# One order for the whole run on each engine, from eleven finer streams, and image 0's keys moved from ScalarE's queue

## The diff under test

The seven streams become eleven and one more for work done once: loads and embeddings, maxima turns, and shared-expert outputs have streams of their own, and each stream lists only the steps in which an engine has a part. Streams run image by image, with no periods; the last maximum of units 2 and 3 (`most`) is a step of VectorE's own. One string for each engine gives the order of its whole run. Inside an image half 0 comes before half 1 in every stream. Image 0's key transfers are issued by ScalarE, all others by SyncE; SyncE's wait for the zeroed stacks stands before image 0's queries alone, and the remaining weight loads stand first in SyncE's list. ScalarE writes the first keys before image 0's `turn1` step and rounds the forward weights directly after it. The fillers of the last image are gone; those of image 0 stay.

The order strings are shown by their first and last lines.

```diff
@@ the streams @@
-def image_of(st):
-
-    if st[0] in ("emb", "stat1", "turn1", "ztl", "q", "k", "v", "queries", "keys"):
-        return 2
...
+def streams(i):
+
+    def front(half):
+        return [("stat1", half), ("turn1", half), ("ztl", half), ("q", half), ("k", half), ("v", half)]
+
+    def behind(half):
+        return [("to", half, 0), ("to", half, 1), ("ant", half), ("oproj", half), ("stat2", half),
+                ("z2t", half), ("gates", half)] + [("route", half, part) for part in range(5)] + [("counts", half)]
+
+    scores, weighing, forward = [], [], []
+    for u in range(NU):
+        scores += [("score", s) for s in range(UNIT_S0[u], UNIT_S[u])] + ([("most", u)] if u >= 2 else [])
     for k in range(NP_):
         weighing.append(("weigh", k))
         if k in UNIT_LAST:
             weighing.append(("take", UNIT_LAST.index(k)))
-    def front(half):
-        return [("emb", half), ("stat1", half), ("turn1", half), ("ztl", half), ("q", half), ("k", half), ("v", half)]
-
-    def behind(half):
-        return [("to", half, 0), ("to", half, 1), ("ant", half), ("oproj", half), ("stat2", half),
-                ("z2t", half), ("gates", half)] + [("route", half, part) for part in range(5)] + [("counts", half)]
-
-    middle = (behind(1) + [("shared", 1), ("turn", 2)] + behind(0) + [("turn", 3)] + front(0) + [("shared", 0)] + front(1) +
-              [("turn", 0), ("turn", 1)])
-    if n == -2:
-        first = front(0) + front(1)
-        first.remove(("emb", 1))
-        first.insert(first.index(("turn1", 0)), ("emb", 1))
-        middle = first + [("turn", 0), ("turn", 1)]
-    forward, combine = [], []
-    for half in (1, 0):
+    for half in range(2):
         for q in range(4 * half, 4 * half + 4):
             forward += [("in", q, 0), ("in", q, 1)] + ([("hid", q - 1)] if q % 4 in (1, 2) else [])
         forward += [("expert", t, g) for t in range(HT * half, HT * half + HT) for g in range(GROUPS)]
-        combine += [("combine", t) for t in range(HT * half, HT * half + HT)]
-    moves = [(what, half, g) for half in range(2) for g in range(2) for what in ("queries", "keys")]
-    return {"s": pass1, "p": pass2, "w": weighing, "m": middle, "f": forward, "c": combine, "d": moves}
-
-
-
-
-FIRST = {
+    first = [("front_weights",), ("constants",), ("first_keys",), ("rest",)] if i == 0 else []
+    return {
+        "s": scores,
+        "p": [("prob", k, j) for k in range(NP_) for j in range(G4)],
+        "w": weighing,
+        "e": [("load", half) for half in range(2) if i] + [("emb", half) for half in range(2)],
+        "a": front(0) + front(1),
+        "t": [("turn", u) for u in range(NU)],
+        "b": behind(0) + behind(1),
+        "h": [("shared", half) for half in range(2)],
+        "f": ([("forward_weights",)] if i == 0 else []) + forward,
+        "c": [("combine", t) for t in range(TILES)],
+        "d": [(what, half, g) for half in range(2) for g in range(2) for what in ("queries", "keys")],
+        "i": first,
+    }
+
+
+def works(engine, i, st):
+
+    kind = st[0]
+    if kind == "keys":
+        return engine == ("sp" if i else "act")
+    if engine == "pe":
+        return kind in ("score", "prob", "weigh", "in", "expert") or kind in MISC
+    if engine == "dve":
+        return (kind in ("score", "most", "turn", "emb", "stat1", "turn1", "ztl", "q", "k", "v", "to", "oproj", "stat2",
+                         "z2t", "route", "in", "shared", "front_weights") or (kind == "expert" and st[2] == 1))
+    if engine == "act":
+        return (kind in ("turn1", "q", "k", "prob", "take", "ant", "z2t", "counts", "hid", "combine", "first_keys",
+                         "forward_weights") or (kind == "route" and st[2] == 1) or (kind == "in" and st[2] == 0)
+                or (kind == "expert" and st[2] == 0))
+    if engine == "pool":
+        return (kind in ("stat1", "v", "stat2", "z2t", "hid", "combine", "constants", "forward_weights")
+                or (kind == "prob" and st[1] in DIAG and st[2] == G4 - 1))
+    return (kind in ("load", "turn", "queries", "rest")
+            or (kind == "combine" and st[1] % HT == HT - 1))
+
+
+ORDER = {
     "pe": (
+        "eeaaaaeessssassssassssassssasstssssessssppassppsspassppwsstppspspwssppasppswsppspassppwsppswsspppspssppw"
+        "sppsasppwsswssbssbssbssasssssssssstssasspsspaspspbppswssppspswpspsappsswssppbspspssbspspftsppsfpspswwbss"
...
+        "sppfssppfspspfsspbsswwwsspphssppwbssppfssppfssppwppftpfpwppbppfppfwwppffppwpfpfppwppfppfppfppbwwpphppfpp"
+        "wppwppppppwwfbfbfbbfbbfffffffffbfhffffff"
     ),
...
     "act": (
+        "iafaaddaaaddppapppappppppppapppppppwppppppppppppawbaapppppppppppappppbppppfppbppbppfpfppppffppppppfppwpf"
...
     "sp": (
+        "ieeddeddetetddddtttddceddttddddtcdtedtcdddtedddtcdtdtecedddtdddtcdtdtecedddtdddtctddteddcetddddtdtcdtddc"
+        "tddddtddcttcddttccc"
     ),
...
-WEAVE = {
...
-def woven(weave, *periods):
-
-    joined = {}
-    for n in periods:
-        for name, stream in streams(n).items():
-            joined.setdefault(name, []).extend((n + image_of(st), st) for st in stream if 0 <= n + image_of(st) < B)
-    left = {name: iter(stream) for name, stream in joined.items()}
-    return [next(left[name]) for name in weave]
-
-
-
-
-
-PROGRAM = {}
-for engine in ("pe", "dve", "act", "pool", "sp"):
-    PROGRAM[engine] = woven(FIRST[engine], -2, -1)
-    for n in range(0, B - 2):
-        PROGRAM[engine] += woven(WEAVE[engine], n)
-    PROGRAM[engine] += woven(LAST[engine], B - 2, B - 1)
-
-
-LAST_FILL = {("expert", HT - 1, 1): 5, ("gates", 1): 6}
...
+def woven(engine):
+
+    left = {}
+    for i in range(B):
+        for name, steps in streams(i).items():
+            left.setdefault(name, []).extend((i, st) for st in steps if works(engine, i, st))
+    taken = {name: iter(steps) for name, steps in left.items()}
+    return [next(taken[name]) for name in ORDER[engine]]
+
+
+PROGRAM = {engine: woven(engine) for engine in ("pe", "dve", "act", "pool", "sp")}
...
@@ -417,6 +380,29 @@
 
             return ap.bitcast(F32)
 
+        def group_rows(part, w, odd, g):
+
+            first = odd * (P // 2) + g * (P // 4)
+            return words(part[first:first + P // 4, w, :])
+
+        def keys(eng, i, half, g):
+
+            if (i, half, g) == (0, 0, 0):
+                eng.wait_ge(first_keys_made, 1)
+            if (i, half, g) == (0, 1, 0) or (i, half, g) == (1, 0, 0):
+                eng.wait_ge(other_keys_made, 1)
+
+            eng.wait_ge(m_taken, after(i, "k", half))
+            if half and i:
+                eng.wait_ge(st_ready, ((i - 1) * NP_ + UNIT_LAST[2 + g] + 1) * G4)
+            elif i > 1:
+                eng.wait_ge(st_ready, ((i - 2) * NP_ + UNIT_LAST[2 + g] + 1) * G4)
+            for n, part in enumerate((qk_h, qk_l, qk_h)):
+                for odd in range(2):
+                    to = slice(odd * ODD + n * DH, odd * ODD + (n + 1) * DH)
+                    eng.dma_start(words(k_stack[to, 2 * g:2 * g + 2, key_place(i, half), :]),
+                                 group_rows(part, 1, odd, g)).then_inc(k_in[half][g], 16)
+
         block = ctx.enter_context(nc.Block())
 
         @block.sync
@@ -439,16 +425,11 @@
             load_x(0, 1)
             for dst, src in ((wv_sb, wv), (bv_sb, bv), (bo_sb, bo)):
                 sp.dma_start(dst[:], src).then_inc(wv_in, 16)
-            sp.wait_ge(queries_zeroed, 2)
-            sp.wait_ge(first_keys_made, 1)
-
-            def group_rows(part, w, odd, g):
-
-                first = odd * (P // 2) + g * (P // 4)
-                return words(part[first:first + P // 4, w, :])
 
             def queries(i, half, g):
 
+                if i == 0:
+                    sp.wait_ge(queries_zeroed, 2)
                 sp.wait_ge(m_taken, after(i, "q", half))
                 if i:
                     sp.wait_ge(st_ready, ((i - 1) * NP_ + UNIT_LAST[2 * half + g] + 1) * G4)
@@ -458,22 +439,6 @@
                         sp.dma_start(words(q_stack[to, half, g * G4 + odd:(g + 1) * G4:2, :]),
                                      group_rows(part, 0, odd, g)).then_inc(q_in[half][g], 16)
 
-            def keys(i, half, g):
-
-                if (i, half, g) == (0, 1, 0):
-                    sp.wait_ge(other_keys_made, 1)
-
-                sp.wait_ge(m_taken, after(i, "k", half))
-                if half and i:
-                    sp.wait_ge(st_ready, ((i - 1) * NP_ + UNIT_LAST[2 + g] + 1) * G4)
-                elif i > 1:
-                    sp.wait_ge(st_ready, ((i - 2) * NP_ + UNIT_LAST[2 + g] + 1) * G4)
-                for n, part in enumerate((qk_h, qk_l, qk_h)):
-                    for odd in range(2):
-                        to = slice(odd * ODD + n * DH, odd * ODD + (n + 1) * DH)
-                        sp.dma_start(words(k_stack[to, 2 * g:2 * g + 2, key_place(i, half), :]),
-                                     group_rows(part, 1, odd, g)).then_inc(k_in[half][g], 16)
-
             def maxima(i, u):
 
```

(145 more changed lines are left out.)

38 lines of the change are left out of this document (removed).

## What the kernel has to compute

```python
h = x.reshape(8, 1024, 29) @ W + pe                      # tokens
z = layernorm(h)
Q, K, V = z @ Wq + bq, z @ Wk + bk, z @ Wv + bv           # 8 heads x 16
attn = softmax((Q @ K.T + causal_mask) / 4)
h = h + (attn @ V) @ Wo + bo
z2 = layernorm(layernorm(h)) * ln_scale + ln_bias
shared = (silu(a) * b) @ shared_out_w.T + shared_out_b    # a, b = z2 @ shared_in_w.T
group = argmax(z2 @ group_gate_w.T + group_bias)          # 2 groups of 4 experts
p = softmax(expert logits of the group); top 2, renormalised
routed = sum_e comb[:, e] * (h_expert @ expert_out_weight[e].T) + counts @ expert_out_bias
h = h + shared + routed
```

## Where the time went without the edit

| | before |
|---|---|
| median of 3 runs | 1009.61 us (1009.12 to 1009.74) |
| profiled execution, its own time | 1010.49 us |
| its span | 1008.8 us |
| busy: TensorE (PE) | 967.3 us (96%) |
| busy: VectorE (DVE) | 764.5 us (76%) |
| busy: ScalarE (ACT) | 599.3 us (59%) |
| busy: GpSimd (POOL) | 327.7 us (32%) |
| granted TensorE clock, mean of the core | 0.995 |
| granted clock from 980 us to the end | 0.94 |
| filler matmuls, 0 to 100 us | 200 records, 32.6 us busy |
| filler matmuls, 860 us to the end | 22 records, 2.8 us busy |

### Profiler output for the unedited kernel

How to read it: one execution, slowest core, us unless ns; L and a number is a source line. 1 busy time by engine, 2 the same in 40 slices (tenths; PEclk the granted TensorE clock), 3 DMA queues, 4 the chain that set the end, 5 groups by cost and what they waited for, 6 DMA issues and landing times.

```text
span 1008.8 us, 17572 instructions
## 1 busy us (share of the span) xinstructions
PE 967.3 (96%) x5694; PEld 664.5 (66%) x5694; DVE 764.5 (76%) x2457; ACT 599.3 (59%) x1366; POOL 327.7 (32%) x472
## 2 busy tenths in 40 slices
PE   7799999999999999999999999999999999999986
PEld 7654566777667676776667666676667676575555
DVE  4598768885898858986789858987688858977233
ACT  3055655576664776567655776657654776646734
POOL 5015313224242234324142244324242242413324
PEclk9899999999999999999999999999999999999999
DMA  1410022001220021100220021200320021200000
GB/s 54 146 49 20 9 69 67 2 1 38 56 62 2 2 76 42 38 1 23 71 62 2 2 74 29 53 2 10 84 59 5 1 54 39 59 2 1 12 1 21
DMA packets 32666, 35.31 MB, mean 35 GB/s; under 512 B 8768, under 2 KB 19008, under 8 KB 32448
## 3 DMA queue, kind: packets, MB, share of 16 engines
q1 hardware_dynamic: 32288, 33.68, 12.7%
q10 hardware_dynamic: 288, 0.52, 0.1%
HBM read 4.28 MB, written 4.19 MB: 8 GB/s over the span
## 4 chain that ended last, share of the span: by engine, by line
PE 84%; DVE 7%; ACT 4%; issue 2%; SPq 1%; DMA 1%; POOL 0%; ACTq 0%; POOLq 0%; DVEq 0%
PE bank_p L605 15%; PE bank_s L579 14%; PE bank_w L623 13%; PE bank_f L707 6%; PE bank_f L708 6%; PE bank_f L709 6%; PE bank_f L514 3%; PE bank_m L673 3%; PE bank_f L516 3%; PE bank_f L515 3%; ACT pt L1061 2%; DVE mx_far L797 2%; PE bank_m L541 2%; PE bank_m L638 2%; PE bank_f L526 1%
## 5 line engine op out<-in xcount | busy, mean ns | idle before, releaser
L1061 ACT ACTIVATE pt<-bank_p 128x512 f32<-128x512 f32 (+3 forms) x768 | 352.7, 491 | 248.2 <-PE bank_p L605 243.6
L801 DVE CUSTOM_DVE_ANT_0 bank_s<-bank_s,causal 128x384 f32<-128x384 f32 (+3 forms) x512 | 244.8, 506 | 40.5 <-PE bank_s L579 34.5
L579 PE MATMUL bank_s<-k_stack,q_stack 112*128 112x512 f32 (+3 forms) x768 | 266.8, 377 | 7.7 <-DVE mx L801 2.4
L605 PE MATMUL bank_p<-q_stack,k_stack 128*128 128x512 f32 (+3 forms) x768 | 256.4, 375 | 9.8 <-ACT pt L1061 9.2
L1212 POOL TENSOR_SCALAR_AFFINE_SELECT pt<-pt 128x512 f32<-128x512 f32 x128 | 82.0, 641 | 386.9 <-ACT pt L1061 386.9
L579 PEld LDWEIGHTS bank_s<-k_stack,q_stack 112*128 112x128 f32 x768 | 141.5, 190 | 93.6 <-DVE mx L801 38.4
L605 PEld LDWEIGHTS bank_p<-q_stack,k_stack 128*128 128x128 f32 x768 | 138.6, 189 | 97.5 <-ACT pt L1061 66.0
L797 DVE TENSOR_REDUCE mx_far<-bank_s 128x1 f32<-128x512 f32 x256 | 166.4, 682 | 18.0 <-PE bank_s L579 17.1
L623 PE MATMUL bank_w<-pt,v 128*32 128x512 f32 (+3 forms) x1536 | 161.2, 497 | 0.5 <-POOL pt L1212 0.3
L707 PE MATMUL bank_f<-wex_h,hid_h 128*128 128x512 f32 x256 | 103.5, 404 | 1.1 <-DVE gate L949 0.7
L708 PE MATMUL bank_f<-wex_l,hid_h 128*128 128x512 f32 x256 | 101.3, 396 | 0.0
(11 more groups left out here) (136 smaller groups left out, 1346.6 us busy)
## 6 DMA issues: line engine op xcount, KB each, us to landing
q_stack<-qk_h SPq DMA_DIRECT2D x128, 64.0 KB, 2.2
k_stack<-qk_h SPq DMA_DIRECT2D x128, 64.0 KB, 2.3
q_stack<-qk_l SPq DMA_DIRECT2D x64, 64.0 KB, 2.2
k_stack<-qk_l SPq DMA_DIRECT2D x64, 64.0 KB, 2.3
out<-h SPq DMA_DIRECT2D x16, 256.0 KB, 2.7
x_sb<-x_t SPq DMA_DIRECT2D x16, 64.0 KB, 2.1
hid<-w_expert SPq DMA_DIRECT2D x1, 1024.0 KB, 5.7
pos_sb<-pos ACTq DMA_DIRECT2D x2, 256.0 KB, 3.4
```

The source lines that it names most:

```text
L579: nc.tensor.matmul(s_bank[s % 2][:, 0:cols], q_stack[0:STACK, half, hd, t % HT * P:(t % HT + 1) * P], k_stack[0:STACK, hd // 2, key_place( ...
L605: nc.tensor.matmul(p_bank[p % 2][:, q0:HALF], k_stack[:, hd // 2, key_place(i, kt // HT), kt % HT * P:(kt % HT + 1) * P], q_stack[:, half, ...
L801: nc.vector.tensor_tensor_reduce(src, src, causal[:, HALF - cols:HALF], 1.0, -3.0e38, ALU.add, ALU.max, mx[:, u, col:col + 1]).then_inc(s_ ...
L1061: nc.scalar.activation(pt[:, k % PT_SLOTS, j, q0:HALF], p_bank[p % 2][:, q0:HALF], ACT.Exp, scale=0.25).then_inc(exp_done, 1)
```

## A guess before measuring

The prediction took a serial start, a long middle where TensorE is full and a serial end to count; savings of 4 + 8 + 1 = 13 us gave 996 us, range 977 to 1013.

## Timing with the edit

About level: a run takes 0.4% less time than it did.

| | before | after |
|---|---|---|
| median | 1010.07 us (1009.12 to 1011.37, 6 runs) | 1006.38 us (1003.94 to 1008.32, 6 runs) |
| ratio of after to before | | 0.996, 95% interval 0.9947 to 0.9972 |
| span of the profiled run | 1008.8 us | 1002.2 us |
| busy TensorE / VectorE / ScalarE / GpSimd | 967.3 / 764.5 / 599.3 / 327.7 us | 951.0 / 774.6 / 596.8 / 328.3 us |
| mean granted clock | 0.995 | 0.982 |

The kernel is 4 us faster by the ratio. The profiled run of after, with its own time of 1003.94 us, is the fastest of six, so its trace shows about 2.5 us more gain than the median. Less than a third of the forecast 13 to 14 us is there; the measured time lies inside the stated range (977 to 1013 us).

What follows compares the result with a forecast made beforehand.

Steps and rivals of the forecast that it cites:

- The start: Serial start of the kernel: first score no earlier, but scores follow one another at once behind it; 4 us saved.
- The middle: Long middle, TensorE busy 296.9 of 300 us: a finer order takes some hidden stalls; 1% of 850 us, 8 us saved.
- The end: Serial end: 22 filler records, 2.8 us busy, go; 1 us saved, less if the clock sinks below 0.94.
- 9.5 us gap: Start, behind the first score at 30.5 us: next score only at 40.2 us, behind image 0's second half; mostly fills.
- the rounding: Start, ScalarE ahead of image 0's queries: loads landed by 19 us, rounding 3,584 columns adds about 4 us.
- The second queue: Start: six key transfers leave ScalarE's queue beside the queries, from about 25 us, landing at 25 + 6 x 0.63 + 2.3 = 31 us.
- the share of 1%: Middle: estimated part of 850 us that a finer order recovers from hidden stalls, 8 us, called most uncertain.

## Review

### Why the prediction was wrong

The prediction gave 996 us: 4 us saved at the start, 8 us in the middle by a finer order, 1 us at the end by dropping fillers. Measured were 1006.4 us for 1010.1, ratio 0.996 (0.9947 to 0.9972).

**The main cause of the outcome.** The new order shortens the dense middle about as forecast, but the start, which was to gain, loses, and the fillers left out at the end cost more than they save. From the last weighed unit of image 1 to that of image 6 the time went from 577.0 to 568.1 us, 4 to 6 us of it for the same work; with the old order in the new code it was 578.0 us again. Two losses stand against this, each shown by undoing it alone; the ratios are to the kernel before in the same session. The preparation of the forward weights has two parts, ScalarE's rounding and GpSimd's split (it subtracts the rounded part from the whole); with both put where these engines are idle, the kernel took 1002.6 us (ratio 0.9917, 4.3 us less). With the last image's fillers put back it took 1003.9 us (ratio 0.9912, 4.8 us less; 3.0 us by the quotients of the medians, 3.7 us in the traces of the last stretch).

**The start (forecast 4 us saved): the step that failed.** The forecast said that scores would run on at once behind the first and fill most of a 9.5 us gap. There was no such gap. The row of the chain at 40.15 us is the seventh score: before, the fourth stood at 32.54 us and the fifth at 38.17, and the 5.6 us between them held 20 filler records and six matmuls for the projections of image 0's second half. The new order puts 30 filler records and the turning of that half's layer norm there, and the way is 6.1 us. So nothing balanced the rounding: ScalarE waited for ten loads until 15.7 us and took the queries at 19.0, TensorE waited 3.8 us ahead of the key projection, and its granted clock from 20 to 40 us was 0.74 where it had been 0.83. The chain up to the first score was forecast at 31 us and came to 32.1, in part by luck: the loads landed 3.3 us earlier than said, the keys took 3.1 us longer to land. With rounding and split late the first score came at 28.5 us, and the second pass started at 55.9 us for 60.6.

**The second queue.** The change moved image 0's key transfers from SyncE's queue to ScalarE's. The forecast let six key transfers leave one behind the other and land in 2.3 us each. The last took 5.4. With all of image 0's keys back on SyncE's queue the ratio was 0.9955, no different from 0.996. The Trainium skill, "DMA: Bandwidth & Descriptors", section "Issuing engines are not separate DMA queues", states that transfers started by several engines run on the same 16 DMA engines and interleave, and that only issuing time is saved. The trace agrees: median landings of 4.2 us with two queues, 2.3 with one.

**GpSimd's split** was not in the sum. It takes 9.3 us. Early, at 20 to 29.5 us, it stands ahead of the layer norm of image 0's second half, whose step on GpSimd began at 29.5 us; with rounding and split late it began at 22.7. With the rounding moved behind the key transfers, and the split only as far as ahead of image 1's layer norm, VectorE waited 13.6 us for it and the kernel took 1013.8 us, 10 us more than with the split later as well. A step that is moved takes along what waits for it on the other engines. How the 4.3 us divide between the early rounding and the early split was not measured.

**The middle (forecast 8 us) held.** The reasoning was that 99% busy hides stalls, since a matmul that waited adds 0.50 us to the chain and one that follows 0.23. In the five images the 480 matmuls of the second pass covered 150.2 us where they covered 158.0, while TensorE's visible idle time grew from 6.4 to 11.5 us. Taken as 4 to 6 us in 577, it is 6 to 9 us for the 850 us that the forecast spoke of. The mechanism was right; the share of 1% came from no row, and that it fits is luck. Which pairs of steps gained is not settled.

**The end (forecast 1 us saved) failed in its sign.** The fillers were priced by their busy time, 2.8 us, and the clock was named only as a reason for less. But they kept the clock up. Without them TensorE stood idle for 3.73 us in the last layer norm, the clock fell to 0.68 on average from 960 to 980 us, and a feed-forward matmul added 0.43 us for 0.23. With them the idle time was 2.20 us and the clock 1.00. The Trainium skill, "TensorE: Matmul & The Clock Gate", section "What's actually happening", has two states, with the slow one as the default that activity releases. The trace agrees: 0.43 and 0.23 us are the two levels, 1.2 and 2.4 GHz. Under the old order the same fillers gave only 1.4 us, by ratios whose intervals overlap; there a group of feed-forward matmuls stands within the same wait, which left 1.41 and 0.25 us idle without fillers.

**The sum, from the traces.** Cut at ScalarE's copies of the last weighed unit of image 1 and of image 6, the kernel before takes 279.3, 577.0 and 152.5 us, the kernel after 289.1, 568.1 and 145.0. The new order does 40 TensorE records more in the first stretch, 26 fewer in the second and 38 fewer in the third, 22 of these the fillers. At 0.11 us for a record of 128 columns and 0.23 us for one of 512 they are worth 7.1 us more, 3.8 us less and 6.0 us less (an estimate). What is left is a loss of about 3 us at the start, a gain of about 5 us in the middle and one of 1.5 us at the end, where the new order gains more than the lower clock loses; with the 2.4 us of fillers no longer done this is about 6 of the 6.6 us between the two profiled spans. The start of this trace is a quick one: the same instructions took 293.1 us to the first cut in another, which would make the loss nearly 7 us. Rounding and fillers were not repaired together.

### What to carry to other kernels

A share of busy near 99% on TensorE can still hide stalls, as it did here; count the time from one step of an image to the same step of a later one, with the records in it, and not the idle time. Price a filler by what the clock does without it, from matmuls at either level, never by its own busy time. When a step is moved to an earlier place, cost it on every engine that takes part, and read the timeline of the engine, not only the chain of waits, before counting a gap as empty.

### What was not expected of the hardware

Two queues whose transfers overlap lengthened the landings of the keys' high parts from 2.3 to 4.2 us in the median, and to 5.4 us for the last ones ahead of the first score, so that one queue had its first score at 30.50 us and two at 32.14 us.

The same start does not take the same time in every run. The kernel after and the one with the last fillers restored are equal up to the last image. In their profiled runs the last weighed unit of image 1 was copied at 289.10 and at 293.07 us, while the five images behind it took 568.1 us in one and 568.2 us in the other. In the start of the slower one the granted clock was lower: 0.91 for 1.00 from 60 to 80 us, and 0.83 for 0.91 from 100 to 120 us. The kernel after spread over 4.4 us in six runs, before over 2.3 us.
